# Row sums of the gated squares: transposes and a free-axis reduction in place of products with a column of ones

### Which function is being tuned?

```python
yg = y * jax.nn.silu(gate)
gsz = D_INNER // G_M                      # 8192 // 8 = 1024
ygr = yg.reshape(b, s, G_M, gsz)          # b, s = 2, 512
ygr = ygr * jax.lax.rsqrt(jnp.mean(ygr * ygr, axis=-1, keepdims=True) + EPS)
y = ygr.reshape(b, s, D_INNER) * gnorm_w
out = jnp.einsum('bsd,od->bso', y, out_proj_w)
return residual + out
```

### Which lines change?

The sum over partitions is made in another way. Before, `squares` multiplied each of the eight 128x128 blocks of `sum_sq` with a column of ones into one column of a PSUM bank. Now it transposes the eight blocks into the two banks of `psX`, and VectorE sums each bank along the free axis into a new tile `total_sq`, before the same scaling and addition of epsilon. In the seven groups that have them, the squares also move ahead of the first half of the products of C on TensorE, and the mean moves ahead of the convolution of that half on VectorE. The counts of uses of the second bank of `psX` go from one to two a group, with the waits on them, and GpSimd waits on a semaphore of its own for the mean.

```diff
--- before.py
+++ after.py
@@ -137,9 +137,9 @@
         gw, _ = put("gnorm_col", [P, TILES], F32)
         dtb, _ = put("dt_bias", [P, 1], F32)
         negA, _ = put("neg_A", [P, 1], F32)
-        ones, _ = put("ones", [P, 1], F32)
         half, _ = put("minus_half", [P, 2, NT], F32)
         vs, _ = put("mean_sq", [P, NT], F32)
+        ms, _ = put("total_sq", [P, NT], F32)
         rg, _ = put("rms_factor", [P, NT], F32)
 
         nwB, _ = put("norm_rows", [P, DM], F32, at=csb_at)
@@ -199,7 +199,7 @@
         l_full, l_free = family("tail")
 
         PT = {"R": (0, 0), "P": (2, 2), "X": (3, 3), "D": (1, 1)}
-        PL = {"R": (0, 0), "P": (2, 2), "X": (2, 1), "D": (4, 4)}
+        PL = {"R": (0, 0), "P": (2, 2), "X": (2, 2), "D": (4, 4)}
 
         Y0, XD0, YS0 = 4, 1, 1
 
@@ -229,7 +229,7 @@
         m_ok = [sem(f"scores_made_head{h}") for h in range(2)]
         xd_ok = sem("hid_dt_decay_made"); st_step = sem("state_step")
         dh_ok = sem("D_hid_made")
-        y_step = sem("y_step"); r_ok = sem("rms_factor_made"); sq_zero = sem("sum_sq_cleared")
+        y_step = sem("y_step"); r_ok = sem("rms_factor_made"); vs_ok = sem("mean_squares_made"); sq_zero = sem("sum_sq_cleared")
         ys_hi = sem("ys_hi_made"); ys_ok = sem("ys_made"); ys_used = sem("ys_first_half_used")
 
         block = ctx.enter_context(nc.Block())
@@ -421,7 +421,7 @@
                     return
                 sp.wait_ge(cb_ok, 2 * g + 4)
                 apart(sp)
-                sp.wait_ge(l_full["X"][1], g + 1)
+                sp.wait_ge(l_full["X"][1], 2 * g + 2)
                 apart(sp)
                 rows(sp, raw_b, B0 + g + 2, rawb_in)
                 rows(sp, raw_c, C0 + g + 2, rawc_in)
@@ -656,6 +656,8 @@
                 j = at(6)
                 if j is not None:
                     freed(pe, f"low1{j}")
+                    if j == 0:
+                        pe.wait_ge(l_free["X"][1], 2 * (G - 1) + 1)
                     transposes(f"lsT1{j}", [LS[:, j]])
                 j = at(4)
                 if j is not None:
@@ -706,10 +708,12 @@
                 def squares():
 
                     pe.wait_ge(y_step, Y0 + 4 * TPG * (g + 1))
-                    ended("X", 0)
-                    for k in range(NT):
-                        mm = pe.matmul(psX[:, 0, k:k + 1], SQ[:, k * P:(k + 1) * P], ones[:], start=True, stop=True)
-                    mm.then_inc(l_full["X"][0], 1)
+                    for i in range(2):
+                        ended("X", i)
+                        for c in range(NCH):
+                            k = (i * NCH + c) * P
+                            mm = pe.transpose(psX[:, i, c * P:(c + 1) * P], SQ[:, k:k + P], ident[:])
+                        mm.then_inc(l_full["X"][i], 1)
 
                 share(0, 0)
                 if last:
@@ -721,8 +725,8 @@
                         b_or_c(0, b)
                     share(1, 0)
                     share(0, 1)
+                    squares()
                     b_or_c(1, 0)
-                    squares()
                     b_or_c(1, 1)
                 for m in range(1, NT):
                     if m == 4 and not last:
@@ -731,10 +735,7 @@
                         for i in range(2):
                             cb(psR[:, i], i).then_inc(cb_ok, 1)
                         for i in range(2):
-                            if i == 0:
-                                pe.wait_ge(l_free["X"][0], 2 * g + 1)
-                            else:
-                                ended("X", 1)
+                            pe.wait_ge(l_free["X"][i], 2 * g + 1)
                             b_tok(psX[:, i], i).then_inc(l_full["X"][i], 1)
                     if m > 1:
                         share(m, 0)
@@ -1476,9 +1477,14 @@
                                  psP[:, b], TILES + G * q + g + 1, l_free["P"][b], d)
 
                 def mean_squares():
-                    dve.wait_ge(l_full["X"][0], 2 * g + 1)
-                    dve.tensor_scalar(vs[:], psX[:, 0, 0:NT], float(G) / DI, RMS_EPS, ALU.mult, ALU.add
-                                      ).then_inc(l_free["X"][0], 1)
+                    for i in range(2):
+                        dve.wait_ge(l_full["X"][i], 2 * g + 1)
+                        dve.tensor_reduce(ms[:, i * NCH:(i + 1) * NCH], psX[:, i].rearrange("p (c i) -> p c i", c=NCH), AX.X,
+                                          ALU.add).then_inc(l_free["X"][i], 1)
+                    for i in range(2):
+                        dve.wait_ge(l_free["X"][i], 2 * g + 1)
+                    apart(dve)
+                    dve.tensor_scalar(vs[:], ms[:], float(G) / DI, RMS_EPS, ALU.mult, ALU.add).then_inc(vs_ok, 1)
 
                 def add(m):
 
@@ -1512,8 +1518,8 @@
                 share_lo(g, 1, 1)
                 bc_conv(0, 1)
                 share_lo(g, 2, 0)
+                mean_squares()
                 bc_conv(1, 0)
-                mean_squares()
                 dve.wait_ge(r_ok, g + 1)
                 add(0)
                 bc_conv(1, 1)
@@ -1561,7 +1567,6 @@
 
             for i in range(4):
                 ln_factor(i + 1, 1, slice(2 * i, 2 * i + 2))
-            pool.memset(ones[:], 1.0)
             pool.memset(SQ[:], 0.0).then_inc(sq_zero, 1)
             pool.wait_ge(sq_zero, 1)
             for k in range(Y0):
@@ -1627,8 +1632,7 @@
                     state_part(pool, t, TPG - 1)
                     gated(pool, t, TPG - 1, False)
                     squared(t, TPG - 1, g)
-                k = 2 * g + 1
-                pool.wait_ge(l_free["X"][0], k)
+                pool.wait_ge(vs_ok, g + 1)
                 pool.tensor_tensor(rg[:], vs[:], half[:, 0], ALU.pow).then_inc(r_ok, 1)
                 apart(pool)
                 pool.memset(SQ[:], 0.0).then_inc(sq_zero, 1)
```

### Where does the old version spend its time?

How to read it: one execution, slowest core, us unless ns; L and a number is a source line. 1 busy time by engine, 2 the same in 40 slices (tenths; PEclk the granted TensorE clock), 3 DMA queues, 4 the chain that set the end, 5 groups by cost and what they waited for, 6 DMA issues and landing times.

```text
span 1642.3 us, 36232 instructions
## 1 busy us (share of the span) xinstructions
PE 1604.7 (98%) x9728; PEld 1349.8 (82%) x9728; DVE 1206.5 (73%) x2312; ACT 1115.0 (68%) x2174; POOL 854.7 (52%) x558
## 2 busy tenths in 40 slices
PE   5799999999999999999999999999999999999998
PEld 4688888888888888888888888888888888888876
DVE  5878874888558875688748886588856887488865
ACT  4778853889358872788538893488726886388833
POOL 2047760678317771377515784077723776157720
PEclk8999999999999999999999999999999999999999
DMA  3144310444024430343204440143303442043301
GB/s 116 39 146 146 122 58 27 144 141 130 6 76 138 125 108 13 103 150 121 61 13 147 127 145 16 61 149 122 115 13 95 134 135 70 13 148 118 122 14 52
DMA packets 72714, 155.33 MB, mean 95 GB/s; under 512 B 9424, under 2 KB 25936, under 8 KB 72656
## 3 DMA queue, kind: packets, MB, share of 16 engines
q1 hardware_dynamic: 72656, 154.75, 29.8%
HBM read 152.09 MB, written 2.62 MB: 94 GB/s over the span
## 4 chain that ended last, share of the span: by engine, by line
PE 94%; DVE 2%; ACT 1%; issue 1%; DMA 1%; POOL 0%; SPq 0%; ACTq 0%; POOLq 0%; DVEq 0%
PE psP L453 47%; PE psD L692 21%; PE psD L631 7%; PE psX L638 6%; PE psX L605 5%; PE psX L584 3%; PE psX L711 1%; PE psR L461 1%; PE psP L475 1%; PE psR L443 1%; DMA chunk_decay<-dt_step 1%; DVE bn_st L1119 0%; PE psX L468 0%; PE psX L453 0%; PE psD L502 0%
## 5 line engine op out<-in xcount | busy, mean ns | idle before, releaser
L453 PE MATMUL psP<-hT_hi,wt_hid 128*128 128x512 f32 x1008 | 344.8, 403 | 0.0
L453 PE MATMUL psP<-hT_hi,wt_gate 128*128 128x512 f32 x1024 | 332.1, 395 | 1.8 <-DVE hidT L1223 1.8
L692 PE MATMUL psD<-wo_hi,yg_split 128*128 128x512 f32 x1024 | 327.0, 393 | 0.0
L962 ACT ACTIVATE scores<-scores,neg_cs_tok 128x128 f32<-128x128 f32 x1024 | 319.1, 390 | 0.8
L1223 DVE SCALAR_TENSOR_TENSOR hidT<-psP,conv_w,hidT 128x511 f32<-128x511 f32 x378 | 281.7, 748 | 37.2 <-ACT hidT L761 7.8
L1594 POOL TENSOR_SCALAR_AFFINE_SELECT scores<-cs_rows 128x1024 f32<-128x1024 f32 x128 | 147.8, 1177 | 233.9 <-PE psD L631 205.1
L938 ACT ACTIVATE yg_split<-yg 128x512 fp32r<-128x512 f32 x128 | 79.9, 631 | 277.2 <-PE psD L692 223.0
L1616 POOL TENSOR_TENSOR hid_dt_decay<-hid_dt,decay_tok 128x384 f32<-128x384 f32 x128 | 104.2, 836 | 287.4 <-DVE hid_dt L1390 252.8
L692 PEld LDWEIGHTS psD<-wo_hi,yg_split 128*128 128x128 f32 x1024 | 192.2, 188 | 42.6 <-DVE yg_split L1361 2.8
L453 PEld LDWEIGHTS psP<-hT_hi,wt_gate 128*128 128x128 f32 x1024 | 192.4, 188 | 41.7 <-DVE hidT L1223 3.4
L453 PEld LDWEIGHTS psP<-hT_hi,wt_hid 128*128 128x128 f32 x1008 | 189.5, 188 | 37.3
(11 more groups left out here) (180 smaller groups left out, 2823.9 us busy)
## 6 DMA issues: line engine op xcount, KB each, us to landing
cs_rows<-running_sums SPq DMA_DIRECT2D x128, 512.0 KB, 5.2
decay_rows<-running_sums SPq DMA_DIRECT2D x128, 192.0 KB, 3.4
raw_hid<-in_in_proj_t SPq DMA_DIRECT2D x66, 256.0 KB, 2.6
raw_gate<-in_in_proj_t SPq DMA_DIRECT2D x64, 256.0 KB, 5.6
wo_raw<-in_out_proj_t SPq DMA_DIRECT2D x64, 256.0 KB, 3.0
residual<-in_x SPq DMA_DIRECT2D x4, 512.0 KB, 5.1
raw_b<-in_in_proj_t SPq DMA_DIRECT2D x8, 256.0 KB, 2.6
raw_c<-in_in_proj_t SPq DMA_DIRECT2D x8, 256.0 KB, 2.8
```

The costliest lines, as they stand in the source:

```text
L453: last = pe.matmul(dst, w, h[:, a, cols], start=(n == 0), stop=(n == 3 * KD - 1))
L692: mm = pe.matmul(psD[:, m % 2], y, w[:, kt], start=(hf == 0 and n == 0), stop=(hf == 1 and n == 11))
L962: last_i = act.activation(LM[:, h, b, c], LM[:, h, b, c], ACT.Exp, bias=nct[:, k, bass.ds(2 * t + h, 1)])
```

### How fast was the old version?

| | |
|---|---|
| median of 3 runs | 1645.4 us (1645.2 to 1646.23) |
| profiled execution | 1644.17 us, span 1642.3 us |
| TensorE busy | 1604.7 us, 98% of the span |
| VectorE busy | 1206.5 us, 73% |
| ScalarE busy | 1115.0 us, 68% |
| GpSimd busy | 854.7 us, 52% |
| mean granted TensorE clock | 0.994 |
| chain that ended last | TensorE 94%, VectorE 2%, ScalarE 1%, DMA 1%, issue 1% |

### Did it help?

Run time stayed within half a per cent, down by 0.37%.

The changed kernel took 1640.13 us (median of 7 runs, 1638.23 to 1643.01), the kernel before 1646.15 us in the same comparison (median of 7, 1645.2 to 1648.24). The ratio is 0.9963, with a 95% interval of 0.9951 to 0.9975: 6.0 us less, between 4 and 8.

What follows compares the result with a forecast made beforehand. The prediction took TensorE, busy 98% of the span, as the bound. Seven groups at 0.91 us gain 6.4 us and the last group loses 0.3, so -6.1 us gives 1639.3 us, range 1637.0 to 1642.8.

Steps and rivals of the forecast that it cites:

- TensorE is the bound, and was to save 0.91 us a group: TensorE's queue: busy 98% of the span; transposes at 0.79 us replace products with ones at 1.70, freeing about 0.91.
- VectorE's reductions fall into idle time: VectorE in seven tails: two reductions, some 1.3 us in place of 0.16, fit where it idles 2.36 us for C's tap.
- the new place: Squares ahead of C's products, mean ahead of C's convolution: should cost nothing in the seven groups with products of B and C.
- Without a gap: Seven tails: the factor is ready before the first addition wants it, so TensorE's next shares follow directly; gain 6.4 us.
- The last group, forecast at 0.3 us more, for a later mean: Last group, factor on the path: reductions and scaling end some 0.3 us later; TensorE's gain there only lengthens its idle time.
- The sum: Whole kernel: -6.4 us from seven groups and +0.3 from the last make -6.1 us, 1639.3 us.

### Why was the prediction right in its sum, and where two of its terms were wrong?

The main cause of the outcome: eight transposes hold TensorE's queue for 0.80 us where the products with ones held it for 1.70, on the engine that is busy for 98% of the span, and VectorE takes the reductions in time that it spent idle. With a small gap of TensorE's that closed as well, that gave 1.14 us in each of seven tails (the parts that close a group), 8.0 us; the last group gave 2.6 back in the profiled execution. Forecast were 1639.3 us, 6.1 less than the 1645.4 known then; measured were 1640.13, 6.0 less than the 1646.15 beside it.

- **TensorE is the bound, and was to save 0.91 us a group.** Right. The queue time fell from 1.70 to 0.80 us. The eight products are 16 instructions, the eight transposes 8, each with a weight load; an instruction takes 0.11 us of the queue in the one and 0.10 in the other, so the gain is in their number. The Trainium skill ("Perfetto Trace Analysis", section Transposes) asks that a transpose be made in the transpose mode and not as a standard matmul, since it skips the arithmetic. No run here made a transpose as a product, so that rule is not tested.
- **VectorE's reductions fall into idle time.** Right. They took 0.68 us each, and behind them VectorE still waited 1.82 us for ScalarE's part of C's convolution (2.36 before).
- **That holds only with the new place.** With the transposes and reductions in the old places, a group took 194.07 us instead of 192.71, and the one run 1655.36 us against 1643.84: VectorE's reductions put off the factor 1/rms, and TensorE lost 1.9 us in each tail waiting for the first addition and 0.6 for the low half behind it. With only the place changed and the products with ones kept, a group took 192.43 us. Neither part makes the gain alone; together they give 191.57.
- **"Without a gap".** The forecast let TensorE's shares follow without a gap and counted the queue time alone. This was wrong, to the gain's side. The kernel before already had a gap: TensorE waited some 0.26 us a tail ahead of the second half of the third block of tokens, for a low half that VectorE made late because it had stood 1.9 us waiting for the factor. With the mean ahead of C's convolution that gap shrank to 0.06 us. With 0.90 of queue time this makes 1.10 of the 1.14 us a group, and the remaining 0.04 is not traced; the whole is 1.6 us more over seven tails than was forecast.
- **The last group, forecast at 0.3 us more, for a later mean.** Wrong in size and in what costs it: 2.6 us more in the profiled execution. The mean came only 0.14 us later after the start of the squares (2.01 us instead of 1.87), less than forecast. But TensorE, done sooner with the squares, idled 3.76 us instead of 2.69 ahead of the second normalisation, which stands behind the mean; the forecast saw this and priced it at nothing. In that wait its granted clock fell to 0.50, 1.2 GHz, for 5.15 us. With the wait filled with transposes of the identity the clock stayed at 1.00 and the stretch from the squares to the end took 67.0 us instead of 69.5 (66.9 before); with the products with ones in the last group alone the wait was 2.69 us, the clock 1.00 and the stretch 66.9. So 2.5 of the 2.6 us are the clock. The size varies: with the transposes and reductions in their old places the wait was 3.76 us too, the clock fell to a mean of 0.60 and 0.75 in the two windows behind it, and the last group lost 1.75 us. The Trainium skill ("TensorE: Matmul & The Clock Gate", section HAM oscillation) tells that a TensorE that waits long enough between bursts starts the next one at the low clock; the trace agrees here, with the clock at 0.50 behind 3.76 us of idle time. That the length alone decides it does not follow: in the kernel with only the place changed, a wait of 2.15 us in the first tile had a clock of 0.50 behind it.
- **The sum.** The two errors, -1.6 and +2.3 us (+1.4 by the last group's other trace), nearly cancel: the total was close partly by luck. Taken together they say where more was to be had: with the last group left as before, the kernel took 1634.77 us against 1643.84, a recorded ratio of 0.9936 (0.9916 to 0.9957).

### What carries over to other kernels?

In this kernel, time taken from the bounding engine counted only if what replaces it, on another engine, ended before that engine's next hand-over: the same 0.9 us was a gain of 1.14 or a loss of 1.36 us a group, by where the reductions stood. Look at each special case of a loop (the last group) on its own, since there the replacement may stand on a serial chain. And when a change lengthens a wait of TensorE, price the matmuls behind the wait at the low clock too, not only the wait.

### What did the runs show of the hardware?

A longer wait of TensorE can cost more than itself: with 1.07 us more idle time in the last group, 5.15 us at a granted clock of 0.50 followed, which cost 2.5 us; in a second execution with the same wait of 3.76 us the lower clock lasted less long and cost 1.6. The length of the wait alone doesn't tell whether the clock falls. In the first tile, where TensorE waits for the first convolution in every kernel, it fell behind a wait of 2.15 us with only the place changed (0.50 in the next window) and of 3.24 us with the full change, and stayed at 1.00 behind 2.85 us with the transposes in the old place, and behind 2.69 us in the last group before. These waits differ from one execution to the next by up to 1.8 us (1.42 to 3.24) ahead of all that was changed; together with the drop of the clock behind the longest one, which with it cost 4.1 us between the two profiled executions, they are a possible reason for the spread of 4.8 us among the runs of the changed kernel, but no run isolated that. What sets the length of these first waits was not tried.
